# Two transformer layers with mixtures of experts: layer 1's weighted expert rows added in memory, and several waits moved

### What is the reference?

```python
def _L0_ffn_ref(x, Wg, bg, bias, W1, b1, W2, b2):      # 16 experts, hidden 256
    logits = jnp.einsum('sbd,de->sbe', x, Wg) + bg + bias
    vals, idx = jax.lax.top_k(logits, 2)
    w = jax.nn.softmax(vals - jnp.max(vals, axis=-1, keepdims=True), axis=-1)
    ...
def _moe(x, Wg, W1, b1, W2, b2):                        # layer 1: E = 8, hidden 512, CAPACITY = 256
    probs = jax.nn.softmax(xf @ Wg, axis=-1)
    vals, idx = jax.lax.top_k(probs, 2)
    w = vals / (jnp.sum(vals, axis=-1, keepdims=True) + 1e-09)
    ...                                                 # combine: w where the token's place < CAPACITY
    for e in range(E):
        h = jax.nn.gelu(xf @ W1[e] + b1[e])
        ye = h @ W2[e] + b2[e]
        out = out + combine[:, e][:, None].astype(xf.dtype) * ye
x = x + _L0_xattn_ref(_layernorm(x, axis=-1), ctx_1024, ...)
x = x + _L0_ffn_ref(_layernorm(x, axis=-1), ...)
x = x + _L1_xattn_ref(_layernorm(x, axis=-1), ctx_1024, ctx_1024, masks, ...)
x = x + _L1_ffn_ref(_layernorm(x, axis=-1), ...)
```

### What was edited?

Layer 1's rows now carry eight exponentials and their own one behind the features and the token number (137 elements for 129). GpSimd and ScalarE write them per sequence before each scatter. After the second matrix product VectorE works out the weight of each row, adds the bias and multiplies. GpSimd's scatters add in memory: even experts into the output, where `x` was stored during attention, odd experts into a second array of 1 MB. One accumulating transfer, issued by GpSimd, then adds that array to the output; the reading back, scaling, adding and storing at the end are gone.

In addition: layer 0's keys are copied in two halves, the second after the queries of sequence 1; the block table of layer 0's first half is spread over an attention iteration and its counts are taken earlier; the expert weight copies have four buffers for two and run one block ahead; the scaling and adding of gathered rows of sequences 4 and 5 stand at the end of an iteration; clearing of the second region comes later; 44 warming matmuls for 16 stand before layer 1's experts.

```diff
+            def row_shares(e):
+                dve.wait_ge(window_in[e], 16)
+                rows, g = m.xb[:, 2 * e:2 * e + 2, :], m.gs[:, e % 2, :]
+                then(dve.tensor_reduce(g, rows[:, :, D + 1:D + 1 + E1N], AX.X, ALU.add))
+                then(stt(g, g, 1e-9, rows[:, :, D + 1], ALU.mult, ALU.add))
+                then(tt(g, g, rows[:, :, D + 2], ALU.add))
+                then(dve.reciprocal(g, g))
+                then(tt(m.gw[:, 2 * e:2 * e + 2], rows[:, :, ROW - 1], g, ALU.mult))
...
             for e in range(E1N):
+                if e + 1 < E1N:
+                    row_shares(e + 1)
                 dve.wait_ge(sem.ey_ps, e + 1)
...
+                then(tt(y, [PJ, PG][e % 2][:, 0:S].rearrange("p (t d) -> p t d", t=2),
+                        m.b2_1[:, e * D:(e + 1) * D].unsqueeze(1).broadcast_to([P, 2, D]), ALU.add))
                 for t in range(2):
-                    i = tt(m.yb[:, 2 * (e % 4) + t, :], [PJ, PG][e % 2][:, t * P:(t + 1) * P], m.b2_1[:, e * D:(e + 1) * D], ALU.add)
+                    i = ts(y[:, t, :], y[:, t, :], m.gw[:, 2 * e + t:2 * e + t + 1], None, ALU.mult)
                 i.then_inc(sem.ey_ok, 1)
-            for b in range(B):
-                dve.wait_ge(last_in[0][b // 2], 16)
-                dve.wait_ge(sem.second_ok, b + 1)
-                add_result(1, b, 0).then_inc(sem.xo_ok, 1)
...
+            pool.wait_ge(sem.stored, 16 * B)
             for e in range(E1N):
                 pool.wait_ge(sem.ey_ok, e + 1)
+                if e >= 2:
+                    pool.wait_ge(back[1][(e - 2) % 4], 32 * ((e - 2) // 4 + 1))
                 for t in range(2):
-                    pool.indirect_dma_start(ys1, bass.IndirectOffsetOnAxis(ap=m.xb[:, 2 * e + t, D:ROW].bitcast(U32), axis=0),
+                    pool.indirect_dma_start([rows_of_out, ys1][e % 2], bass.IndirectOffsetOnAxis(ap=m.xb[:, 2 * e + t, D:D + 1].bitcast(U32), axis=0),
                                             m.yb[:, 2 * (e % 4) + t, :], None, bounds_check=last_place,
-                                            oob_is_err=False).then_inc(back[1][e % 4], 16)
-            for b in range(B):
-                pool.wait_ge(sem.scaled, b + 1)
-                x = m.x[:, 2 * b:2 * b + 2, :]
-                pool.tensor_tensor(x, x, m.last[:, 1, 2 * b:2 * b + 2, :], ALU.add).then_inc(sem.second_ok, 1)
+                                            oob_is_err=False, compute_op=ALU.add).then_inc(back[1][e % 4], 16)
+            for e in (E1N - 2, E1N - 1):
+                pool.wait_ge(back[1][e % 4], 32 * (e // 4 + 1))
+            pool.dma_start(rows_of_out.rearrange("(p r) d -> p (r d)", r=4), ys1.rearrange("(p r) d -> p (r d)", r=4),
+                           accum_op=ALU.add, max_dma_last_dim=2048).then_inc(sem.merged, 16)
...
+            def gaps(b):
+                pool.wait_ge(sem.top_ok, b + 1)
+                v = m.v8[:, 2 * b:2 * b + 2, :]
+                pool.tensor_tensor(m.ee[:, b % 2, :, :], v, v[:, :, 0:1].broadcast_to([P, QT, E1N]), ALU.subtract).then_inc(sem.gap_ok, 1)
+            def put_shares(b):
+                pool.wait_ge(sem.exp_ok, b + 1)
+                xl, e = m.xl[:, b % XLB], m.ee[:, b % 2, :, :]
+                pool.tensor_copy(xl[:, :, :, D + 1:D + 1 + E1N], e.unsqueeze(1).broadcast_to([P, 2, QT, E1N]))
+                pool.tensor_copy(xl[:, :, :, ROW - 1], e[:, :, 0:2].rearrange("p t k -> p k t")).then_inc(sem.share_ok, 1)
...
             for b in range(B):
                 if b + 1 < B:
                     second_copy(b + 1)
-                send_second(b)
+                put_shares(b)
+                send_second(b, 0)
+                if b + 2 < B:
+                    gaps(b + 1)
+                send_second(b, 1)
+                if b + 2 == B:
+                    gaps(b + 1)
...
-            k_rows(0)
+            k_rows(0, 0, B // 2)
...
             q_rows(0, 1)
+            k_rows(0, B // 2, B)
...
-                wait(dve, sem.bh_ps, J - 1)
-                copy(m.w1b[:, J % 2, :], m.w1_0[:, bass.ds(e * F0, F0)]).then_inc(sem.bw_ok, 1)
+                wait(dve, sem.bh_ps, J - 3)
+                copy(m.w1b[:, J % 4, :], m.w1_0[:, bass.ds(e * F0, F0)]).then_inc(sem.bw_ok, 1)
...
-            warm_up(PA[0], 16)
+            warm_up(PA[0], 44)
...
-                    return [(weights, 0, 0), (xnT, 2), (scale_rows, 4, 0), (weights, 0, 1), (q_high, 2), (weights, 0, 2), (q_middle, 2),
-                            (guess, None), (weights, 0, 3), (scale_rows, 4, 1), (maxima, 1), (sums, 0), (xlT, -1), (normal, 3)]
+                    return [(weights, 0, 0), (xnT, 2), (early_rows, 4, 0), (weights, 0, 1), (q_high, 2), (weights, 0, 2), (q_middle, 2),
+                            (guess, None), (weights, 0, 3), (early_rows, 4, 1), (maxima, 1), (sums, 0), (shares, -2), (xlT, -1), (normal, 3), (late_rows, 4)]
```

More of the change, by code:

```diff
@@ L45 @@
 REG1 = 2 * TOK
-ROW = D + 1
+ROW = D + 10
 SKIP = 1 << 20
 XLB = 3
+LATE = 6
 class Named:
@@ L74, in tensors @@
     m.ids = sb("ids", [P, NT, 2], I32)
+    m.ee = sb("ee", [P, 2, QT, E1N])
+    m.gs = sb("gs", [P, 2, QT])
+    m.gw = sb("gw", [P, 2 * E1N])
     m.padrow = sb("padrow", [P, 2 * ROW])
@@ L297, in mixture_kernel @@
         sem.ey_ok = ctx.enter_context(nc.semaphore("ey_ok"))
[L298 to L301, removed]
+        sem.merged = ctx.enter_context(nc.semaphore("merged"))
+        sem.top_ok = ctx.enter_context(nc.semaphore("top_ok"))
+        sem.gap_ok = ctx.enter_context(nc.semaphore("gap_ok"))
+        sem.exp_ok = ctx.enter_context(nc.semaphore("exp_ok"))
+        sem.share_ok = ctx.enter_context(nc.semaphore("share_ok"))
         sem.stored = ctx.enter_context(nc.semaphore("stored"))
@@ L400, in fill, with clear, k_rows @@
                                  m.zero).then_inc(sem.filled, 16)
-            def clear(h):
+            def clear(h, part):
                 sp.wait_ge(sem.zero_ok, 1)
[L405 to L409, removed]
+                e = 8 * part
+                sp.dma_start(xs0[h].rearrange("(e r) d -> r e d", e=E0N)[0:P, e:e + 8, :],
+                             m.zero.rearrange("p (e d) -> p e d", e=8)).then_inc(cleared[h], 16)
+            def k_rows(L, first, end):
                 if L == 1:
@@ L413, in k_rows @@
                     sp.wait_ge(sem.k_split, 3 * L + part + 1)
-                    sp.dma_start(m.krep[16 * i:16 * i + 16, :, :, :].rearrange("r c b k -> r c (b k)"),
-                                 [m.kh, m.km, m.kl][part][:, :]).then_inc(sem.krep_in, 16)
+                    sp.dma_start(m.krep[16 * i:16 * i + 16, :, first:end, :].rearrange("r c b k -> r c (b k)"),
+                                 [m.kh, m.km, m.kl][part][:, S2 * first:S2 * end]).then_inc(sem.krep_in, 16)
             load_x(1)
@@ L436, in _ @@
             q_rows(0, 1)
+            k_rows(0, B // 2, B)
             load_x(2)
-            clear(0)
+            clear(0, 0)
+            clear(0, 1)
             def later(L, i):
@@ L451, in later @@
                         sp.dma_start(dst, src).then_inc(sem.in_l1, 16)
+                if i in (4, 5):
+                    clear(1, i - 4)
                 if i == 3:
@@ L483, in _ @@
                 if J == 19:
-                    k_rows(1)
+                    k_rows(1, 0, B)
                 if J == 54:
@@ L499, in expert_weights, with keep_rows @@
                     sp.dma_start(m.b2_1, a["L1_ffn_b2"].rearrange("e d -> (e d)").partition_broadcast(P)).then_inc(sem.in_w1, 16)
-            steps(1, [(q_rows, 2), (expert_weights, 0)], first=0)
+            def keep_rows(L, b):
+                sp.wait_ge(sem.x1_ok, B + b + 1)
+                sp.dma_start(rows_of_out[b * S:(b + 1) * S, :].rearrange("(t p) d -> p t d", p=P),
+                             m.x[:, 2 * b:2 * b + 2, :]).then_inc(sem.stored, 16)
+            steps(1, [(keep_rows, -1), (q_rows, 2), (expert_weights, 0)], first=0)
             sp.wait_ge(sem.table_ok, 3)
@@ L507, in _ @@
             for e in range(E1N):
-                sp.dma_start(m.xb[:, 2 * e:2 * e + 2, :], xs1[bass.ds(row[e], CAP), :].rearrange("(h p) d -> p h d", p=P)).then_inc(window_in[e], 16)
+                sp.dma_start(m.xb[:, 2 * e:2 * e + 2, :], xs1[bass.ds(row[e], CAP), :].rearrange("(p h) d -> p h d", h=2)).then_inc(window_in[e], 16)
+            sp.wait_ge(sem.stored, 16 * B)
             for done in back[1]:
                 sp.wait_ge(done, 16 * 2 * E1N // len(back[1]))
[L511 to L519, removed]
+            sp.wait_ge(sem.merged, 16)
         @block.tensor
@@ L730, in ranks @@
                 pe.wait_ge(sem.oh_ok, n + 1)
-                after_read("PG")
-                read["PG"] = (sem.own_ok, n + 1)
+                if n == SPLIT - 1:
+                    counts(0)
+                else:
+                    after_read("PG")
+                    read["PG"] = (sem.own_ok, n + 1)
                 if L == 0:
@@ L1024, in add_result @@
                     x = m.x[:, 2 * b + t, :]
```

(141 more changed lines are left out.)

81 lines of the change are left out of this document (37 added, 44 removed).

### Where does the old version spend its time?

One profiled execution on the slowest core, in us unless ns is written; L12 is line 12 of the kernel. 1 busy time (PEld: TensorE's weight loads), 2 busy tenths in 40 slices (PEclk: granted clock), 3 DMA queues, 4 the chain that ended last, 5 costly groups with the idle time before them and its releaser, 6 DMA issues.

```text
span 367.3 us, 7630 instructions
## 1 busy us (share of the span) xinstructions
PE 272.0 (74%) x2133; PEld 203.7 (55%) x2149; DVE 227.8 (62%) x898; ACT 188.3 (51%) x525; POOL 148.1 (40%) x178
## 2 busy tenths in 40 slices
PE   7467879888769988778989758888887475999100
PEld 2325556555447787667888535566655223899000
DVE  6767758888865666668767735999887530111060
ACT  2446746665434745455678445777655112564050
POOL 6330005444438311335740077235545770254460
PEclk9688969999967999999999995999999656999855
DMA  8766865564913333825544316444453114011281
GB/s 182 99 88 174 239 206 154 170 212 129 312 65 102 89 105 91 172 60 151 146 129 123 96 43 209 122 107 137 132 159 123 38 55 119 16 36 36 89 240 43
DMA packets 70136, 45.91 MB, mean 125 GB/s; under 512 B 8528, under 2 KB 66512, under 8 KB 70096
## 3 DMA queue, kind: packets, MB, share of 16 engines
q1 hardware_dynamic: 65280, 37.22, 37.5%
q0 software_dynamic: 3680, 7.56, 7.0%
q10 hardware_dynamic: 1136, 0.66, 1.2%
HBM read 21.92 MB, written 15.62 MB: 102 GB/s over the span
## 4 chain that ended last, share of the span: by engine, by line
PE 41%; DVE 24%; issue 10%; DMA 10%; ACT 5%; POOL 3%; SPq 3%; ACTq 1%; DVEq 1%; POOLq 0%
PE ps L813 8%; PE ps L822 7%; DVE mx L1018 5%; PE ps L890 4%; PE ps L899 3%; SPq L434 2%; PE ps L686 2%; PE ps L678 2%; PE ps L803 2%; DMA krep<-kl 2%; PE ps L663 2%; PE ps L625 2%; PE ps L664 2%; DVE x L1026 2%; DVE xl L1221 2%
## 5 line engine op out<-in xcount | busy, mean ns | idle before, releaser
L1821 POOL DMA_INDIRECT xs<-xl,slot x32 | 31.5, 984 | 75.7 <-DVE slot L1183 68.4
L1741 ACT ACTIVATE oT<-ps,b 128x128 f32<-128x128 f32 x124 | 38.8, 364 | 24.6 <-PE ps L813 22.8
L1655 ACT ACTIVATE pT<-ps 128x512 f32<-128x512 f32 x64 | 37.6, 593 | 21.6 <-PE ps L664 21.0
L1849 POOL DMA_INDIRECT hT<-ys,yrow x32 | 32.5, 1016 | 40.0 <-issue 31.2
L1018 DVE TENSOR_REDUCE mx<-ps 128x8 bf16<-128x512 f32 x64 | 43.1, 684 | 7.4 <-PE ps L625 7.2
L813 PE MATMUL ps<-xbT,w1b 128*128 128x128 f32 x248 | 39.9, 284 | 8.0 <-ACT xbT L1594 4.6
L822 PE MATMUL ps<-w,oT 128*128 x248 | 40.1, 284 | 1.2 <-ACT oT L1741 0.4
L813 PEld LDWEIGHTS ps<-xbT,w1b 128*128 128x128 f32 x248 | 32.7, 192 | 13.6 <-ACT xbT L1594 7.3
L1838 POOL DMA_INDIRECT xs<-xl,slot x32 | 32.0, 1001 | 12.6 <-issue 8.1
L822 PEld LDWEIGHTS ps<-w,oT 128*128 128x128 f32 x248 | 32.5, 191 | 4.3 <-issue 4.0
L664 PE MATMUL ps<-qst,kst 128*128 128x256 bf16 x128 | 34.0, 291 | 0.0
(11 more groups left out here) (242 smaller groups left out, 630.3 us busy)
## 6 DMA issues: line engine op xcount, KB each, us to landing
w<-in_L_ffn_W SPq DMA_DIRECT2D x24, 256.0 KB
xb<-xs SPq DMA_DIRECT2D x62, 64.0 KB
ys<-yb SPq DMA_DIRECT2D x14, 256.0 KB, 2.3
qst<-qh SPq DMA_DIRECT2D x45, 64.0 KB, 2.5
xs<-hT SPq DMA_DIRECT2D x4, 512.0 KB, 5.3
w<-in_L_ffn_W SPq DMA_DIRECT2D x16, 128.0 KB
ys<-hT SPq DMA_DIRECT2D x4, 512.0 KB, 5.2
w<-ys SPq DMA_DIRECT2D x8, 256.0 KB, 5.6
```

What stands on the lines that cost most here:

```text
L1655: fn(m.pT[:, 2 * u:2 * u + 2, :].rearrange("p c q -> p (c q)"), PT_[u % 2][:], ACT.Exp, scale=SCALE).then_inc(sem.pT_ok, 1)
L1741: i = fn(m.h0[:, J % 2, g * P:(g + 1) * P], [PT_[0], PT_[1], PO][J % 3][:, g * P:(g + 1) * P], ACT.Relu, bias=m.b1_0[:, bass.ds(e, 1), g])
L1821: pool.indirect_dma_start(xs0[b // SPLIT], bass.IndirectOffsetOnAxis(ap=m.slot[:, 2 * b + t, k:k + 1], axis=0), m.xl[:, b % XLB, 0, t, 0:D ...
L1849: pool.indirect_dma_start(m.yl[:, b % 4, k, t, :], None, ys0[b // SPLIT], bass.IndirectOffsetOnAxis(ap=m.yrow[:, 2 * b + t, k:k + 1], axis=0),
```

### How fast was the old version?

| | |
|---|---|
| time, median of 3 runs | 367.15 us (365.35 to 367.5) |
| profiled execution | 369.34 us, span 367.3 us |
| TensorE matmul busy | 272.0 us (74%) |
| VectorE busy | 227.8 us (62%) |
| ScalarE busy | 188.3 us (51%) |
| GpSimd busy | 148.1 us (40%) |
| chain that ended last | PE 41%, DVE 24%, issue 10%, DMA 10% |

### Faster or slower?

New time over old: 0.957, so faster.

The changed kernel takes 350.3 us, median of 10 runs (349.68 to 351.78), against 367.37 us for the kernel before, measured again beside it. The ratio is 0.957 with a 95% interval of 0.953 to 0.960. The forecast was 359 us, 353.5 to 366. The profiled execution spans 350.2 us for 367.3 before. A run more than 1.5% above the fastest of its kernel counts as slow: the traced one of the kernel before (369.3 us, fastest 362.6) is such a run, and so are two of the four with the block table put back.

What follows compares the result with a forecast made beforehand. The prediction took everything at the program's end to wait for memory. From 367.15 us it subtracted 2.5, 4, 1.5, 1 and 1 and added 1.7, giving 358.9; it predicted 359 us, range 353.5 to 366.

Steps and rivals of the forecast that it cites:

- Table spread and weights copied ahead: Layer 0's block table spread out and expert weight copies asked for one block ahead: together 1 us gained.
- Keys in halves: At the start, key copies take 6.2 us; half the bytes land about 2 us sooner, less six more issues: 1.5 us gained.
- Rows scaled at the iteration's end: Layer 1's first iteration: attention work runs during ScalarE's 4.8 us wait for gathered rows; 4 us gained.
- The ending: Program end: accumulating transfer of 12 us replaces 15.4 us; added scatters and VectorE step cost 1 us; net gain 2.5 us.
- the exponentials: Made and copied before layer 1's last scatters, a round trip between GpSimd and ScalarE on the path: 1.7 us lost.
- 5.9 us stay: Program end: some 5.9 us of the 367.3 us span follow the last landing and remain after the change.
- Accumulating at under half speed: Rival for the ending: final transfer takes 22 us, waiting scatters hold GpSimd some 2 us more; ends near 371 us.
- Longer warm-up: Before layer 1's experts: may bring the first expert's 3.8 us near the next one's 2.0; 1 us gained.

### Why was the prediction wrong?

The direction was right and the size was not: 8.4 us faster were forecast, 17.1 measured, and 350.3 us lies below the range. The main cause of the gain is in layer 0, in two small moves of VectorE's work, and not in the adding in memory: in the traces 6.3 of the 17.1 us are gained around the block table and 6.4 in the 62 blocks.

- **Table spread and weights copied ahead, forecast together at 1 us: this step failed, and it is the main cause.** With the table of layer 0's first half put back in one piece, the two iterations around it took 22.7 us for 17.2 in the new kernel, and the two comparable runs took 352.4 and 357.0 us against 350.3. With the weight copies back in their own block's step the kernel took 357.1 us. The forecast gave no working for its 1 us. What it left out for the table shows in the kernel before: VectorE works on it for some 4 us, TensorE stands for 2.3 us, and the granted clock falls to 0.50 for 10 us, as in these stretches (us; busy time and instructions of PE, PEld, DVE, ACT, POOL; granted clock; DMA share; GB/s):

```profile
100.00:102.00 2.00, 1.93 (x16) 1.34 (x14) 1.76 (x13) 0.81 (x2) 1.52 (x2) 1.00 0.87 321
102.00:104.00 2.00, 0.00 (x0) 0.00 (x0) 1.90 (x7) 0.65 (x2) 1.86 (x2) 0.93 0.29 96
104.00:106.00 2.00, 1.74 (x14) 1.33 (x14) 1.61 (x11) 0.54 (x2) 0.06 (x1) 0.50 0.00 0
```

Nine matmuls put into that gap, with the table still in one piece, kept the clock at 1.00 and brought the two iterations to 19.9 us and the kernel to 353.2 us. So of the 5.5 us, 2.8 are the clock and 2.7 VectorE's own time. The Trainium skill, "TensorE: Matmul & The Clock Gate", part 1, says that the slow clock is the default and activity releases it; the traces agree, with 0.50 behind the gap and 1.00 when the gap was filled.
- **The weight copies.** The profile before doesn't point to them: it puts 4.6 us of the matmuls' waits in the block stage down to ScalarE's transposed rows `xbT` and 1.1 to the weights. But the products wait for two things, and ahead of 18 of the 19 products that had to wait the copy of the weights ended last, 7.7 us in all. It stood in VectorE's queue behind the result and the small jobs of the step before. One block ahead, the 62 blocks take 82.0 us for 88.4 (82.0 to 84.1 in all five traces with the lead). With four buffers but no block ahead they still took 88.5.
- **Keys in halves, forecast 1.5 us.** The first keys were ready 2.2 us earlier (18.9 for 21.1 us), and the trace is 2.2 us ahead at sequence 2, though not in between: the sums of sequence 0 came at the same time, 37.7 and 37.9 us. The size is near by luck, if at all: no run isolates it, and across the traces of the new kernel and its variants sequence 2 comes between 55.8 and 59.3 us.
- **Rows scaled at the iteration's end, forecast 4 us: mis-sized.** From the last block to the sums of layer 1's sequence 0, 2.9 us were gained, and 1.8 us lost again up to sequence 7. GpSimd gathers at 1.3 us each, four for a sequence, whatever the order; the wait of 4.8 us on ScalarE became waits of 6.3 us on VectorE for the scaled rows. Net 1.1 us; in the traces of the new kernel's variants the same stretch gives 0.9 to 2.4 us. No run isolates it.
- **The ending, forecast 2.5 us gained, less 1.7 us for the exponentials: net near, terms off.** The accumulating transfer of 1 MB took 8.3 us from issue to landing, not 12, and 8.2 us were gained behind the last scatter's landing (13.2 for 21.4 us to the end). Of these, 2.4 us came behind the very last landing, where the forecast let 5.9 us stay: it was 6.4 us before and is 4.0 after. Accumulating at under half speed, with a last transfer of 22 us, which the forecast held possible, did not come, and no scatter waited for an earlier one in the trace. But an accumulating scatter holds GpSimd for 1.55 us where a plain one held it for 0.98, so that GpSimd can no longer catch up at the end of the expert stage, and each lands a microsecond later: 3.8 us lost where 1 was forecast. The exponentials cost 3.2 us ahead of the expert windows. With the old ending put back and all else new the kernel took 350.2 us: adding in memory as built is worth nothing that these runs can show.
- **Longer warm-up, forecast 1 us: nothing came.** Its 44 matmuls ended before the window landed, and TensorE stood for 3.15 us. The granted clock was 0.50 from 296 to 300 us and the first product took 3.79 us, as before. With the old ending the windows came sooner, right behind the warm-up, and the clock was 1.00: that stretch was 2.1 us shorter.

Along the two traces the 17.1 us are 2.1 up to sequence 5 of layer 0, 6.3 from there to the first block, 6.4 in the blocks, 1.1 to layer 1's sequence 7 and 1.2 behind it. The second and the third are shown by undoing one move each, which costs 5.5 us around the table and 6.5 us in the blocks. With the clearing early again the kernel took 351.1 us, 0.8 more, which is within the spread of the runs. The keys and the rows scaled late are read from the traces.

The scatters after, read from the list of one line's instructions (duration min/median/max ns, first and last start us), and the same line in the kernel before:

```profile
L1999 POOL DMA_INDIRECT out<-yb,xb x8: 1549/1549/1584, 305.9 to 330.1; - x8
L1999 POOL DMA_INDIRECT ys<-yb,xb x8: 1549/1549/1567, 309.7 to 333.8; - x8
```

```profile
L1929 POOL DMA_INDIRECT ys<-yb,xb x16: 980/982/991, 317.7 to 343.6; - x16
```

Four scatters of two experts now take 7.4 us with their gaps, as long as TensorE takes for two experts (3.7 us each), where plain ones took 5.2. TensorE's last two products end 1.8 us apart, and GpSimd needs its 3.7 us for each: from the first product's end to the last scatter's issue it is 29.7 us for 26.9 before, and the landing takes 0.9 us more. The Trainium skill, "DMA: Bandwidth & Descriptors", section "SWDGE vs HWDGE vs iDMA", says that accumulating transfers can be issued from GpSimd alone; in this kernel all of them stand in GpSimd's queue, which agrees.

What the exponentials cost is seen on GpSimd after, ahead of the last sequence's scatters (timeline):

```profile
282.28 0.97 POOL L1898 DMA_INDIRECT xs<-xl,slot  x1 [0.30 <-issue]
283.27 0.23 POOL L1883 TENSOR_TENSOR ee<-v 128x16 f32<-128x16 f32 x1
283.81 0.21 POOL L1889 COPY xl<-ee 128x32 f32<-128x32 f32 x1 [0.31 <-ACT ee L1736]
283.96 0.18 POOL L1890 COPY xl<-ee 128x4 f32<-128x4 f32 x1
285.00 1.01 POOL L1898 DMA_INDIRECT xs<-xl,slot  x1 [0.85 <-issue]
```

From one scatter to the next are 2.7 us, where the kernel before has 1.3: 1.4 us for operations of 0.2 us each, a round trip to ScalarE, and 0.85 us until the queue scatters again. Delays ahead of the two sequences before it make up the rest of the 3.2 us.

### What carries over to other kernels?

Price a lump of small instructions on one engine by what it starves: how long TensorE stands, and what its clock costs afterwards. Where a product waits for several semaphores, compare the end of each input with its start before believing the named one, and ask for an input a step early when its producer has a long queue. And before moving an addition into a transfer, compare the issuing engine's time for each transfer with the pace of the stage: here scatters of 1.55 us for 0.98 gave back 3.8 of the 8.2 us that the shorter end gained.

### What did the runs show of the hardware?

- An indirect scatter of 128 rows of 512 bytes held GpSimd for 1.55 us with addition in memory and 0.98 us without, and landed 3.3 us after its issue for 2.3.
- One accumulating transfer of 1 MB between two arrays in memory landed 8.3 us after its issue. The profile shows 202 and 190 GB/s in the two stretches of 2 us from 340 us on, while it ran.
- A stretch of about 2 us in which TensorE did nothing, at 98 us, was followed by a granted clock of 0.50 from 102 to 114 us, with TensorE busy for 1.3 to 2.0 of every 2 us. The kernel before shows the same behind a gap of 2.3 us, from 104 to 114 us. With nine matmuls in the gap it stayed at 1.00.
